# Streaming one head's values, or three heads' values, past each block of weighted scores

**Trace summary.** One profiled execution on the slowest core, in us unless ns is written; L12 is line 12 of the kernel. 1 busy time (PEld: TensorE's weight loads), 2 busy tenths in 40 slices (PEclk: granted clock), 3 DMA queues, 4 the chain that ended last, 5 costly groups with the idle time before them and its releaser, 6 DMA issues.

```text
span 615.7 us, 8969 instructions
## 1 busy us (share of the span) xinstructions
PE 557.8 (91%) x2728; PEld 452.8 (74%) x2728; DVE 352.0 (57%) x853; ACT 213.9 (35%) x372; POOL 89.0 (14%) x110
## 2 busy tenths in 40 slices
PE   3397988887899999979999999999999999999994
PEld 3164665566788887757888888888878888888884
DVE  6468899877777777865424345344363434542232
ACT  2223142242666663334411236112162222441120
POOL 5114343233300023310000010000100000100001
PEclk9588979886899999988999999999999999999998
DMA  7565444525954739830000000000000000000000
GB/s 202 123 164 150 105 118 78 140 85 189 341 215 149 192 70 353 175 96 1 1 0 2 0 35 1 0 2 0 27 9 0 0 0 0 34 0 0 0 0 34
DMA packets 57752, 47.57 MB, mean 77 GB/s; under 512 B 37278, under 2 KB 48542, under 8 KB 57316
## 3 DMA queue, kind: packets, MB, share of 16 engines
q1 hardware_dynamic: 51960, 28.29, 17.8%
q0 software_dynamic: 5616, 18.88, 9.3%
q10 hardware_dynamic: 148, 0.04, 0.0%
HBM read 40.58 MB, written 2.10 MB: 69 GB/s over the span
## 4 chain that ended last, share of the span: by engine, by line
PE 69%; DVE 4%; issue 2%; ACT 2%; DVEq 0%; POOL 0%; ACTq 0%; POOLq 0%
PE ps L794 52%; PE ps L570 6%; PE ps L573 3%; PE ps L572 2%; PE ps L558 2%; DVE xn L1096 1%; PE ps L765 1%; PE ps L564 1%; ACT al L1024 1%; PE ps L566 1%; PE ps L565 1%; PE ps L779 1%; PE ps L626 0%; ACT h L1059 0%; DVE sc L1344 0%
## 5 line engine op out<-in xcount | busy, mean ns | idle before, releaser
L794 PE MATMUL ps<-hBt,h 128*128 128x512 f32 x512 | 117.4, 390 | 0.0
L794 PE MATMUL ps<-hA,h 128*128 128x512 f32 x512 | 117.2, 390 | 0.0
L794 PEld LDWEIGHTS ps<-hA,h 128*128 128x128 f32 x512 | 95.9, 188 | 20.2 <-DVE hA L1390 0.4
L794 PEld LDWEIGHTS ps<-hBt,h 128*128 128x128 f32 x512 | 95.8, 188 | 20.2 <-DVE hBt L1390 0.4
L1059 ACT ACTIVATE h<-ps,scol 128x512 f32<-128x512 f32 x64 | 44.1, 690 | 175.4 <-PE ps L794 175.3
L794 PE MATMUL ps<-xT,w 128*128 128x512 f32 x256 | 60.7, 397 | 0.2 <-issue 0.2
L794 PEld LDWEIGHTS ps<-xT,w 128*128 128x128 f32 x256 | 46.8, 190 | 13.4 <-DVE h L1385 2.5
L1405 DVE CAST hBt<-h 128x512 fp32r<-128x512 f32 x32 | 13.7, 427 | 73.7 <-ACT h L1059 73.7
L1405 DVE CAST hA<-h 128x512 fp32r<-128x512 f32 x32 | 13.7, 427 | 70.1 <-ACT h L1059 70.1
L412 POOL TENSOR_TENSOR rstd<-ve,mhalf 128x4 f32<-128x4 f32 x16 | 16.4, 1023 | 251.0 <-DVE ve L1091 251.0
L570 PE MATMUL ps<-xT,l 128*128 128x512 f32 x96 | 40.5, 421 | 4.7 <-issue 2.7
(11 more groups left out here) (170 smaller groups left out, 931.5 us busy)
## 6 DMA issues: line engine op xcount, KB each, us to landing
looked<-w_all_in SPq DMA_DIRECT2D x16, 704.0 KB, 4.8
h<-w_all_in POOLq DMA_DIRECT2D x16, 512.0 KB, 6.4
V<-ctx_in SPq DMA_DIRECT2D x32, 128.0 KB, 4.4
Qb<-xT SPq DMA_DIRECT2D x64, 64.0 KB, 2.4
w<-w_all_in POOLq DMA_DIRECT2D x3, 1024.0 KB, 6.9
x<-x_in SPq DMA_DIRECT2D x4, 512.0 KB, 4.3
kstA<-ctxT_in SPq DMA_DIRECT2D x4, 512.0 KB, 5.3
kstC<-ctxT_in SPq DMA_DIRECT2D x4, 512.0 KB, 5.5
```

The costliest lines, as they stand in the source:

```text
L794: last = mm(o, a, b, start=(k == 0 and p == 0), stop=(k == n_k - 1 and p == 1))
```

**Starting point.**

| | before |
|---|---|
| profiled execution's own time | 617.22 us |
| span of the profile | 615.7 us |
| granted TensorE clock, mean of the span | 0.947 |
| TensorE matmul (PE) busy, share | 557.8 us, 91% |
| TensorE weight load (PEld) busy, share | 452.8 us, 74% |
| VectorE (DVE) busy, share | 352.0 us, 57% |
| PE, PEld, DVE busy from 39 to 143 us (104 us) | 88.36, 64.15, 86.67 us |
| granted TensorE clock, mean of 39 to 143 us | 0.875 |

**Computes.**

```python
def _mlstm_cell(q, k, v, igate_w, igate_b, fgate_w, fgate_b, ln_scale):
    ...
    D_mat = jnp.exp(log_D - max_log_D)
    qk = jnp.einsum('hsd,htd->hst', qh, kh) / np.sqrt(DH)
    C = qk * D_mat
    normalizer = jnp.maximum(jnp.abs(C.sum(axis=-1, keepdims=True)), jnp.exp(-max_log_D))
    h = jnp.einsum('hst,htd->hsd', C / (normalizer + EPS), vh)
...
x = x + _L0_xattn_ref(_layernorm(x, axis=-1), ctx_1024, ctx_1024, ...)
x = x + _L0_ffn_ref(_layernorm(x, axis=-1), ...)
x = x + _L1_xattn_ref(_layernorm(x, axis=-1), ctx_1024, mask_BxS2_if1, ...)
x = x + _L1_ffn_ref(_layernorm(x, axis=-1), ...)
```

**Patch.** Each product streams the 33 columns of its own head. The results stand 33 columns apart in PSUM instead of 99, and `V` holds 8 heads instead of 10.

```diff
 VW = DH + 1
-PVW = 3 * VW
+PVW = VW
...
-        V = place(r1, "V", [P, 2, Q, NH + 2, VW], F32)
+        V = place(r1, "V", [P, 2, Q, NH, VW], F32)
...
                         last = mm(ps[:, PV + quad, j * PVW:(j + 1) * PVW], Cts[q % 2][:, quad, j, :],
-                                  V[:, par, q, h:h + 3, :], start=True, stop=True)
+                                  V[:, par, q, h, :], start=True, stop=True)
```

**Outcome.** Run time went up by 0.88%.

The kernel with 33 columns takes 622.35 us (median of 20 runs, 619.91 to 632.24), the kernel before 616.95 us (20 runs): 1.0088 times as long, 95% interval 1.0069 to 1.0108. Three of the 20 runs, near 632 us with a granted clock of 0.913, are left out of the ratio. The change is slower by about 5.4 us.

A forecast was written before the change was run, and what follows sets the result against it. The prediction took VectorE and TensorE by turns as the limit of the first stage, 39 to 143 us. From 614 us it took 1 us of direct gain and added 4 us for slow spells: 617 us, range 607 to 634.

The forecast's parts named there:

- the weight load, and not the columns, sets the pace of the products: First stage, 39 to 143 us: one load starts every 0.119 us, which fewer columns leave alone; direct gain 0 to 1 us.
- a tail of about 0.06 us per batch row: Products, first stage: only the last record's tail shrinks, at most about 0.06 us per batch row, 1 us in all.
- thinner work prolongs the slow spells a little: TensorE clock, first stage: streaming a third of the columns lengthens half-clock time slightly, adding about 4 us.
- the prediction's strongest way to a clearly slower kernel: First stage: thin stream loses the clock, slow spells double from 26 us, costing 13 us, near 626 us; slower overall 0.40.
- the columns might set the pace after all: Products, first stage: columns set the pace, 13 us saved, perhaps 6 pass VectorE, 608 us; faster overall 0.12.
- The saving of up to 0.8 us per batch row: Products, first stage: the most each batch row would save if columns set the pace, 13 us in all.

**Why the prediction was right or wrong.**

**The main cause.** The kernel with 33 columns is slower because TensorE stays at half clock longer. Its time at half clock between 39 and 143 us grows from 26 to 54 us (mean granted clock 0.875 and 0.739), and the kernel takes 622.35 instead of 616.95 us, 1.0088 times as long (1.0069 to 1.0108). With the columns cut to 33 and everything else left in its old place the kernel took 1.0115 times the time before; with 99 columns made of the same 33 three times over it took 1.002 times, an interval that holds 1. So it is the columns streamed that matter, needed or not.

**That the weight load, and not the columns, sets the pace of the products: borne out, on thin evidence.** It was read from matmuls of 256 columns in the next stage that also start every 0.12 us. In the same stage matmuls of 512 columns start every 0.23 us:

```profile
161.83 0.40 PE L573 MATMUL ps<-xT,l 128*128 128x512 f32 x1
162.06 0.39 PE L570 MATMUL ps<-xT,l 128*128 128x512 f32 x1
```

That is twice the distance for twice the columns, so there the columns may well have set the 0.12 us. The rows could say that 99 columns need less than that, and not that the load takes it. The change itself showed it: with 33 columns a load still starts every 0.119 us, and 16 of them take 1.98 us in both kernels.

**That only a tail of about 0.06 us per batch row is saved: right.** At full clock the products of one batch row follow those of the one before after 4.36 us instead of 4.43 us.

**That thinner work prolongs the slow spells a little, for about 4 us: the direction was right and the time near, the size of the spells was not, and the near time is in part luck.** The time at half clock doubled, which was the prediction's strongest way to a clearly slower kernel, with as many again costing 13 us. The doubling came, at a price of 5.4 us. So two misses offset each other: spells much longer than forecast, and each microsecond of them cheaper. The forecast of 617 us was also 3 us above the 614.02 us of the three runs known then; the kernel before took 616.95 us in 20 runs, so the shift to compare is 5.4 us against 3. The step that failed in that second way is the price: half of each added half-clock microsecond was charged to the end, and 5.4 us for 28 are 0.19. In the profiled pair the kernel with 33 columns had spent about 10 us more at half clock by 104 us, and its products came 2.1 us late; from 65 to 91 us VectorE was busy 23.1 of 26 us and hid the rest. In the spell of about 30 us that followed (10 us in two spells before) the lag grew by another 5.7 us, to 7.8 us, and VectorE's waits for TensorE in the whole stage grew from 11.4 to 17.0 us. Then the next stage returned 2.8 us, in a shorter wait and in a slow spell that only the kernel with 99 columns had there, so that the span ended 4.0 us later. That a spell off the path costs little is supported from the other end: the kernel with 99 columns and three idle stretches filled held the clock at 1.00 from 39 to 130 us and took 0.9976 times the time before, an interval that holds 1, though the added matmuls may have used up part of a gain.

**That the columns might set the pace after all, for 608 us: refuted** by the unchanged 0.119 us. The saving of up to 0.8 us per batch row in that sum had no row behind it; 0.07 us was measured.

**How far the clock as the link is shown.** At full clock the kernel with 33 columns (the thin kernel) is the faster one by 0.07 us per batch row, so the loss has to come from the rest, and the trace puts it into stretches at 0.50. It is not the chance of one profile: over a whole run the granted clock was 0.913 to 0.932 in the 20 runs with 33 columns and 0.934 to 0.956 in 44 runs of the kernel before. Giving TensorE useless work in two kinds of idle stretch cut the thin kernel's excess from 0.88% to 0.43%; the kernel with 99 columns took 0.9986 with the same work, and the rest of the distance between these two goes with the clock of their single runs (at equal clock the thin one comes out 0.8 us faster by estimate, with a standard error of 1.1 us), which is a correlation and no test of its own. What stays open is what a thin stream takes when no spell is left at all, as none of the kernels reached that.

**What to carry to other kernels.**

Fewer columns per load buy almost nothing where the columns do not set the pace: compare the starts of the loads, not the count of columns. Before trimming such work, look in the granted clock at how TensorE comes back from its slow stretches and what it streams there; here padding columns cost 0.07 us per batch row and were worth 5.4 us in all. And do not price a slow spell at its full length: here an added microsecond at half clock cost, by estimate from the lag, about 0.2 us where VectorE was busy most of the time (2.1 us for 10) and 0.27 us where VectorE waited (5.7 us for 21), not 0.5 us.

**What the runs showed of the hardware.**

A TensorE without gaps in the records can stay at half clock. From 107 to beyond 137 us the kernel with 33 columns ran at 0.50, with PE busy 5.00 us of every 5 from 112 us on, through three blocks of products. The same kernel with values and results in their old place did it too, at 0.50 from 117 to 130 us with PE busy 13.00 of 13 us. The kernel with 99 columns was back at 1.00 at 127 us, with one block of products at half clock behind it. What ends a spell is not settled by this: an earlier spell of the kernel with 99 columns, from 107 to 110 us, ended before any products.

An fp32 weight load goes with the granted clock: in a row of 16 one starts every 0.119 us at 1.00 (1.98 us for all) and every 0.227 us at 0.50 (3.74 us).

The Trainium skill, page "TensorE: Matmul & The Clock Gate", Part 1, says that the throttled state is the default and that activity releases it. The trace agrees in that both kernels lose the clock after idle time; but here 25 us of back-to-back matmuls did not release it when the products were thin. The Trainium skill, page "Trainium Kernel Development and Optimization", section "Performance Expectations", warns that matmul busy time is a bad metric for how close a kernel is to its roofline, because matmuls are pipelined. This case agrees: PE busy rose from 557.8 to 566.4 us in the kernel that streams fewer columns.
